# A conditioned S5 block on one Trainium2 core: C's table matmul, Lambda's turn, w1's low part, and the order of statistics and gelus

## The chip, the cores and the metric

The kernel runs on 1 core of one Trainium2 chip. The metric is the device time of one execution in microseconds (us). Engines are named as in the profile: PE (TensorE), DVE (VectorE), ACT (ScalarE), POOL (GpSimd), SP (SyncE).

## What is computed

A block of a state-space model with conditioning. The batch is 128, the sequence 32 steps, the width D = 128, the state P = 32 complex numbers, the hidden layer 512.

```python
mod = t @ Wm + bm
shift_a, scale_a, gate_a, shift_ff, scale_ff, gate_ff = jnp.split(mod, 6, axis=-1)
y_mod = _ln(y) * (1 + scale_a[:, None]) + shift_a[:, None]
a_y = _s5(y_mod, Lam_re, Lam_im, B_re, B_im, C_re, C_im, D_diag, log_step)
y = y + gate_a[:, None] * a_y
cond = t @ Wc + bc
scale_c, shift_c = jnp.split(cond, 2, axis=-1)
y_norm = _ln(y) * (1 + scale_c[:, None]) + shift_c[:, None]
y_mod = y_norm * (1 + scale_ff[:, None]) + shift_ff[:, None]
h = jax.nn.gelu(y_mod @ W1 + b1)
ff_y = h @ W2 + b2
return y + gate_ff[:, None] * ff_y
```

`_ln` is a layer norm over the width, and `_s5` the recurrence x[l] = Lam_bar x[l-1] + B_bar u[l] with the output 2 Re(C x) + D u, where Lam_bar = exp(Lam exp(log_step)) and B_bar = ((Lam_bar - 1) / Lam) B.

## The kernel before

The 32 steps are cut into 8 chunks of 4; a chunk is a tile of 128 (batch) by 512 (4 steps of 128). The engines run five lists of instructions written out by hand, which meet in semaphores alone, so each engine does its work in exactly the order of the code.

**The chunk's way.** VectorE takes the statistics of x (`raw_stats_of`, then `mean_var_of`, L446 and L453), GpSimd makes 1/sqrt(var + eps) and the bias of the normalisation of them (`rstd_of(0, c)`, four small operations, L280 to L291, of which the power, L286, is the long one), ScalarE normalises (`norm1`, L774). TensorE turns the result (`turn_n`, L875), VectorE scales it into uT (`scale_input`, L586). TensorE then takes the states two steps at a time: `state_inputs` (L926, L927, and for a later chunk the first carry) and `state_carried` (L911) which multiplies the earlier state by the carry matrices; VectorE adds a constant and puts the states in z (`state`, L594). `state_outputs` (L948 for the first two chunks, L954 after them) multiplies by C's table, VectorE multiplies by the gate and adds the skip term (`gate_state`, `add_state`, L602 to L612), and y1 is there. From chunk 2 on the skip term comes from GpSimd: `shift_x` (L301), `scale_skip` (L309) and `add_skip` (L318), each 128x512.

The second half begins with the statistics of y1 and `rstd_of(1, c)`. For chunks 2 to 6 ScalarE normalises (`norm2`, L784), VectorE scales (`scale_w`, L620), GpSimd shifts (`shift_w`, L354), and w is there; for chunks 0, 1 and 7 VectorE does it alone (`scale_direct_w`, `shift_direct_w`, L632 and L644). TensorE turns w (`turn_w`, L875), ScalarE copies it out as v_hi (`high_v`, L793), VectorE makes the rest v_lo (`low_v`, L653), and each `hidden` (L991 to L995) is a group of three matmuls: w1_lo with v_hi, w1_hi with v_hi, w1_hi with v_lo. w1_hi is a copy of w1 rounded by ScalarE, w1_lo = w1 - w1_hi, which VectorE makes in `low_w1` (L572). Chunk 0 uses w1 whole (L988). ScalarE applies gelu (L799), and `feed_forward` (L1026) multiplies by w2, four parts f to a chunk. VectorE adds the result to y1 (`add_ff`) and SP stores it.

**The turns.** Each engine's list has a prologue, then a loop over i. In turn i TensorE does chunk i's `hidden` and `feed_forward`, in between the states of chunk i + 2, and turns w of chunk i + 1 and n of chunk i + 3. What stands ahead of the loop, from the first `hidden` on, is called turn 0 here. In turn i GpSimd does `scale_skip` and `add_skip` of chunk i + 2 (from i = 2 on), `shift_w(i + 1)`, `shift_x(i + 3)`, `rstd_of(0, i + 4)` and `rstd_of(1, i + 2)`. ScalarE does two gelus, `norm2(i + 1)`, `norm1(i + 3)`, two gelus and `high_v(i + 1)`; from i = 4 on the second gelu comes behind `norm2`:

```python
gelu(0, i)
if i <= 3:
    gelu(1, i)
if i + 1 < NC - 1:
    norm2(i + 1)
if i >= 4:
    gelu(1, i)
```

**The prologue.** TensorE runs warm-up matmuls on ones (`warm`, L879), turns cond, turns Lambda's and log_step's rows into columns by matmuls with a single 1 (L1037, L1042), and makes the modulation. VectorE computes Lam_bar from the columns, with chunk 0's statistics in between. C's table for `state_outputs` is `q_table` times C (L1074); ScalarE copies it into `cT_pair`.

The code around it, with the lines of the profile:

## Time and profile before

| | us |
|---|---|
| median of 3 runs | 105.9 (105.88 to 106.42) |
| the profiled execution, its own time | 104.86 |
| its span, first to last instruction | 103.1 |

| engine | busy us | share of the span |
|---|---|---|
| PE (TensorE) | 97.5 | 95% |
| DVE (VectorE) | 77.2 | 75% |
| POOL (GpSimd) | 65.0 | 63% |
| ACT (ScalarE) | 54.4 | 53% |

Times of single instructions count from the start of the span. A matmul's end is modelled by the profiler, so on TensorE the distance between starts tells more than the busy time. A float32 matmul of 128 columns is two instructions (passes); a transposition is one.

### The profile page before, as it was taken

How to read it: one execution, taken by the hardware profiler on the slowest of the kernel's cores; microseconds unless marked ns; L12 is line 12 of the kernel's file. 1: busy time of each engine (PE TensorE's matmuls, PEld its weight loads, DVE VectorE, ACT ScalarE, POOL GpSimd, SP SyncE). 2: the span in 40 equal slices, each digit the busy share in tenths (PEclk: the TensorE clock that was granted, in tenths of full speed). 3: DMA queues.
4: the chain of work that ended last, by engine and by line, in shares of the span. 5: the costliest groups of instructions: out<-in, count | busy, mean ns of one | idle time of the engine just before them, and what ended most of it. 6: DMA issues, size and time to landing. Idle time of an engine off the chain costs nothing.

```text
span 103.1 us, 2061 instructions
## 1 busy us (share of the span) xinstructions
PE 97.5 (95%) x667; PEld 84.1 (82%) x667; DVE 77.2 (75%) x301; ACT 54.4 (53%) x121; POOL 65.0 (63%) x118
## 2 busy tenths in 40 slices
PE   5999899999999999979999999998999999999990
PEld 5887488986777989678978897987898989888880
DVE  5299987998997999999495968957695489807072
ACT  0604927992565252873955495459537352373600
POOL 2975497648594998799979887896959604000000
PEclk9999999999999999999999999999999999999999
DMA  1678980000000000200200020011001100020202
GB/s 31 142 230 244 283 327 20 6 3 3 0 0 0 0 6 3 102 0 0 102 0 6 0 102 0 0 42 66 0 0 56 45 0 0 10 102 0 102 25 76
DMA packets 4537, 5.51 MB, mean 53 GB/s; under 512 B 872, under 2 KB 2350, under 8 KB 4527
## 3 DMA queue, kind: packets, MB, share of 16 engines
q1 hardware_dynamic: 4108, 5.18, 15.3%
q10 hardware_dynamic: 290, 0.20, 0.7%
q8 instruction: 5, 0.08, 0.3%
q14 instruction: 6, 0.04, 0.1%
q0 software_dynamic: 128, 0.00, 0.1%
HBM read 3.29 MB, written 2.10 MB: 52 GB/s over the span
## 4 chain that ended last, share of the span: by engine, by line
PE 53%; POOL 20%; DVE 11%; ACT 6%; DMA 3%; issue 3%; SPq 2%; POOLq 0%; DVEq 0%; ACTq 0%
PE p_y L1026 17%; POOL rstd L286 6%; PE p_t L875 5%; PE p_h L991 5%; PE p_h L995 4%; PE p_h L992 4%; DMA x_sb<-in_x_dram 3%; ACT n L784 3%; POOL x_shifted L301 3%; POOL w L354 2%; POOL skip L318 2%; POOL skip_part L309 2%; PE p_bc L926 2%; PE p_bc L911 2%; DVE raw_stats L446 2%
## 5 line engine op out<-in xcount | busy, mean ns | idle before, releaser
L799 ACT ACTIVATE h<-p_h,b_col 128x512 f32<-128x512 f32 x32 | 21.6, 686 | 26.7 <-PE p_h L995 23.5
L1026 PE MATMUL p_y<-w_sb,h 128*128 128x128 f32 x232 | 30.8, 277 | 0.4 <-ACT h L799 0.3
L1026 PEld LDWEIGHTS p_y<-w_sb,h 128*128 128x128 f32 x232 | 28.2, 192 | 1.6 <-ACT h L799 1.3
L286 POOL TENSOR_TENSOR rstd<-var_eps,minus_half 128x4 f32<-128x4 f32 x16 | 16.7, 1045 | 0.2
L774 ACT ACTIVATE n<-x_sb,norm_bias,rstd 128x128 f32<-128x128 f32 x32 | 13.2, 488 | 1.6 <-POOL norm_bias L291 1.6
L991 PE MATMUL p_h<-v_hi,w_lo 128*128 128x512 f32 x28 | 12.3, 440 | 0.0
L992 PE MATMUL p_h<-v_hi,w_hi 128*128 128x512 f32 x28 | 11.0, 394 | 0.0
L995 PE MATMUL p_h<-v_lo,w_hi 128*128 128x512 f32 x28 | 11.0, 394 | 0.0
L784 ACT ACTIVATE n<-y,norm_bias,rstd 128x128 f32<-128x128 f32 x20 | 8.2, 483 | 2.3 <-POOL norm_bias L291 2.3
L280 POOL TENSOR_SCALAR var_eps<-mean_var 128x4 f32<-128x4 f32 x16 | 3.7, 232 | 8.5 <-DVE mean_var L453 7.8
L318 POOL TENSOR_TENSOR skip<-skip_part,x_shifted 128x512 f32<-128x512 f32 x6 | 7.6, 1271 | 2.1 <-DVE w L644 1.3
L354 POOL TENSOR_TENSOR w<-w_part,shift 128x512 f32<-128x512 f32 x5 | 6.4, 1279 | 3.4 <-DVE w_part L620 3.4
L594 DVE TENSOR_TENSOR z<-p_bc,shift_state 128x128 f32<-128x128 f32 x15 | 4.3, 285 | 5.4 <-PE p_bc L927 3.2
L301 POOL TENSOR_TENSOR x_shifted<-x_sb,skip_shift 128x512 f32<-128x512 f32 x6 | 8.1, 1357 | 0.1
L653 DVE TENSOR_TENSOR v_lo<-p_t,v_hi 128x512 fp32r<-128x512 f32 x7 | 4.8, 685 | 4.0 <-ACT v_hi L793 4.0
L602 DVE TENSOR_TENSOR p_bc<-p_bc,gate_a 128x512 f32<-128x512 f32 x8 | 5.5, 692 | 3.0 <-PE p_bc L954 2.4
L309 POOL TENSOR_TENSOR skip_part<-n,skip_scale 128x512 f32<-128x512 f32 x6 | 7.6, 1274 | 0.0
L446 DVE BATCH_NORM_STATS2 raw_stats<-x_sb 128x6 f32<-128x128 f32 x32 | 7.3, 278 | 0.1
L446 DVE BATCH_NORM_STATS2 raw_stats<-y 128x6 f32<-128x128 f32 x32 | 7.0, 281 | 0.3
L995 PEld LDWEIGHTS p_h<-v_lo,w_hi 128*128 128x128 f32 x28 | 5.3, 188 | 1.3
L453 DVE BATCH_NORM_AGGREGATE mean_var<-raw_stats 128x2 f32<-128x6 f32 x64 | 6.0, 155 | 0.4
L991 PEld LDWEIGHTS p_h<-v_hi,w_lo 128*128 128x128 f32 x28 | 5.3, 189 | 1.2
(223 smaller groups left out, 201.2 us busy)
## 6 DMA issues: line engine op xcount, KB each, us to landing
x_sb<-in_x_dram SPq DMA_DIRECT2D x8, 256.0 KB, 5.4
out_dram<-y SPq DMA_DIRECT2D x7, 256.0 KB, 2.0
w_sb<-in_L_cond_W_dram SPq DMA_DIRECT2D x2, 256.0 KB, 4.9
wmod<-in_L_cond_Wm_dram SPq DMA_DIRECT2D x1, 256.0 KB, 3.6
out_dram<-y SPq DMA_DIRECT2D x4, 64.0 KB, 1.6
wmod<-in_L_cond_Wm_dram ACTq DMA_DIRECT2D x1, 128.0 KB, 2.3
wmod<-in_L_cond_Wc_dram SPq DMA_DIRECT2D x1, 128.0 KB, 3.9
cond_sb<-in_cond_dram ACTq DMA_DIRECT2D x1, 64.0 KB, 1.9
```

Source lines behind the costliest of these rows:

```text
L286: pool.tensor_tensor(rstd[k][:, c, :], var_eps[k][:, c, :], minus_half[:, :], ALU.pow) \
L301: pool.tensor_tensor(steps(x_shifted[:, s, :]), steps(x_sb[:, c, :]), over_steps(skip_shift), ALU.add) \
L309: pool.tensor_tensor(steps(skip_part[:, s, :]), steps(n1[:, c % 4, :]), over_steps(skip_scale), ALU.mult) \
L318: pool.tensor_tensor(skip[:, s, :], skip_part[:, s, :], x_shifted[:, s, :], ALU.add) \
L446: ins = dve.bn_stats(raw_stats[k][:, c, j, :], src[:, c, j * D:(j + 1) * D])
L774: nc.scalar.activation(n1[:, c % 4, at], x_sb[:, c, at], ACT.Identity, bias=norm_bias[0][:, c, j:j + 1], scale=rstd[0][:, c, j:j + 1]) \
L784: ins = nc.scalar.activation(n2[:, c % RING, at], y1[:, c, at], ACT.Identity, bias=norm_bias[1][:, c, j:j + 1], scale=rstd[1][:, c, j:j + 1])
L799: nc.scalar.activation(h[:, c % 2, f, :], p_h[f % 2][:, :], ACT.Gelu_apprx_tanh, bias=b1_col[:, f:f + 1]).then_inc(h_ready, 1)
L991: pe.matmul(p_h[f % 2][:, :], w1_lo[:, tile], hi, start=True, stop=False)
L992: pe.matmul(p_h[f % 2][:, :], w1_hi[:, tile], hi, start=False, stop=False)
L995: pe.matmul(p_h[f % 2][:, :], w1_hi[:, tile], lo, start=False, stop=True).then_inc(w1_done, 1)
L1026: ins = pe.matmul(ff_bank[:, j * D:(j + 1) * D], h[:, c % 2, f, j * NB:(j + 1) * NB], w2_sb[:, f, :], start=False, stop=ends)
```

## The change

Seven pieces. (1) C's table matmul goes ahead of `state_carried(0)` on TensorE. (2) log_step has a row of its own, and Lambda's two parts lie in two partitions, so one transposition turns both in place of two matmuls of two passes each; it stands between the first two modulation matmuls. Of the three warm-up matmuls behind log_step one stays, one is moved behind the modulation by feature, and one goes. (3) `low_w1` moves from VectorE to GpSimd, between `shift_x(2)` and `rstd_of(0, 3)`. (4) From turn 4 on ScalarE does both gelus ahead of `norm2`. (5) Chunk 4's statistics are taken in turn 0: on VectorE two steps ahead of `shift_direct_w(1)` and two behind `scale_input(3)`, and `state(2, 1)` ahead of them; on GpSimd `rstd_of(0, 4)` behind `add_skip(2)`; on ScalarE `norm1(4)` ahead of the loop, before the gelus of turn 1; on TensorE in turn 1 `turn_n(4)` and `feed_forward(2, 1)` ahead of `turn_w(2)`. (6) On TensorE in turn 2 `turn_w(3)` is now ahead of `feed_forward(2, 2)`, as in the later turns. (7) On GpSimd `rstd_of(1, i + 2)` is ahead of `rstd_of(0, i + 4)` in each turn, and `rstd_of(1, 2)` ahead of `add_skip(3)`; on VectorE `scale_w` comes behind both `state` operations in all turns.

```diff
+            low_w1()
             rstd_of(0, 3)
             scale_skip(2)
             rstd_of(1, 1)
             pool.wait_ge(w_ready, 2)
             add_skip(2)
+            rstd_of(0, 4)
             shift_x(3)
             scale_skip(3)
+            rstd_of(1, 2)
             add_skip(3)
-            rstd_of(1, 2)
-            rstd_of(0, 4)
...
+                if i + 2 < NC:
+                    rstd_of(1, i + 2)
                 if i + 4 < NC:
                     rstd_of(0, i + 4)
-                if i + 2 < NC:
-                    rstd_of(1, i + 2)
...
             scale_direct_w(1)
+            state(2, 1)
+            raw_stats_of(0, 4, [0, 1])
             shift_direct_w(1)
-            state(2, 1)
             scale_input(3)
-            low_w1()
+            raw_stats_of(0, 4, [2, 3])
+            mean1(4)
             low_v(1)
...
-            raw1(4)
-            mean1(4)
             state(3, 0)
...
             high_v(1)
+            norm1(4)
             for i in range(1, NC):
                 gelu(0, i)
-                if i <= 3:
-                    gelu(1, i)
+                gelu(1, i)
                 if i + 1 < NC - 1:
                     norm2(i + 1)
-                if i >= 4:
-                    gelu(1, i)
-                if i + 3 < NC:
+                if i >= 2 and i + 3 < NC:
                     norm1(i + 3)
...
-            warm(p_c, 3)
-            pe.wait_ge(lam_landed, 32)
-            for k in range(2):
-                last = pe.matmul(p_t2[:, k:k + 1], lam_rows[:, k, :, :].rearrange("o g p -> o (g p)"),
-                                 ones[0:1, 0:1], start=True, stop=True)
-            last.then_inc(lam_in_psum, 1)
+            warm(p_c, 1)
             pe.wait_ge(condT_ready, 1)
             pe.wait_ge(wmod_a_landed, 16)
             modulation_by_feature(p_y[0][:, 0:NB], 0)
+            pe.wait_ge(lam_landed, 32)
+            turn(p_t2[:, 0:2], lam_rows[:, :, :].rearrange("k g p -> k (g p)"), 2).then_inc(lam_in_psum, 1)
             modulation_by_feature(p_y[0][:, NB:2 * NB], D).then_inc(modT_in_psum, 1)
+            warm(p_c, 1)
...
             state_inputs(0)
-            state_carried(0)
             pe.wait_ge(cT_plain_ready, 1)
             pe.wait_ge(q_table_ready, 1)
             pe.matmul(p_y[0][:, 2 * D:3 * D], q_table[:, :, :].rearrange("k g p -> k (g p)"), cT[:, :],
                       start=True, stop=True).then_inc(cT_in_psum, 1)
+            state_carried(0)
...
-                if i == 2:
+                if i == 1:
+                    turn_n(i + 3)
                     feed_forward(2, i)
                     turn_w(i + 1)
                 else:
                     turn_w(i + 1)
                     feed_forward(2, i)
-                if i + 3 < NC:
+                if i >= 2 and i + 3 < NC:
                     turn_n(i + 3)
                 feed_forward(3, i)
```

The order on the engines at three places. First TensorE at the first carry, before (L911 is the carry, L1074 C's table, L948 `state_outputs(0)`):

```order
L926 MATMUL p_bc<-uT,bT 128x128
L927 MATMUL p_bc<-uT,bT_odd 128x128
L911 MATMUL p_bc<-z,carry 128x128
L1074 MATMUL p_y<-cT,q_table 128x128
L971 MATMUL p_bc<-d_diag,uT 128x128 x3
L948 MATMUL p_bc<-cT_pair,z 128x256 x2
```

and of the change (its lines are two or more less; L909 is the carry):

```order
L924 MATMUL p_bc<-uT,bT 128x128
L925 MATMUL p_bc<-uT,bT_odd 128x128
L1069 MATMUL p_y<-cT,q_table 128x128
L909 MATMUL p_bc<-z,carry 128x128
L969 MATMUL p_bc<-d_diag,uT 128x128 x3
L946 MATMUL p_bc<-cT_pair,z 128x256 x2
```

The table's matmul and the carry have changed places; what follows is the same.

Second GpSimd from `add_skip(2)` to the end of turn 0, before (a 1 at a name's end is the first normalisation, here chunk 4's, a 2 the second, here chunk 2's):

```order
L318 TENSOR_TENSOR skip<-skip_part,x_shifted 128x512
L301 TENSOR_TENSOR x_shifted<-x_sb,skip_shift 128x512
L309 TENSOR_TENSOR skip_part<-n1,skip_scale 128x512
L318 TENSOR_TENSOR skip<-skip_part,x_shifted 128x512
L280 TENSOR_SCALAR var_eps2<-mean_var2 128x4
L284 TENSOR_SCALAR neg_mean2<-mean_var2 128x4
L286 TENSOR_TENSOR rstd2<-var_eps2,minus_half 128x4
L291 TENSOR_TENSOR norm_bias2<-neg_mean2,rstd2 128x4
L280 TENSOR_SCALAR var_eps1<-mean_var1 128x4
L284 TENSOR_SCALAR neg_mean1<-mean_var1 128x4
L286 TENSOR_TENSOR rstd1<-var_eps1,minus_half 128x4
L291 TENSOR_TENSOR norm_bias1<-neg_mean1,rstd1 128x4
```

and of the change:

```order
L319 TENSOR_TENSOR skip<-skip_part,x_shifted 128x512
L281 TENSOR_SCALAR var_eps1<-mean_var1 128x4
L285 TENSOR_SCALAR neg_mean1<-mean_var1 128x4
L287 TENSOR_TENSOR rstd1<-var_eps1,minus_half 128x4
L292 TENSOR_TENSOR norm_bias1<-neg_mean1,rstd1 128x4
L302 TENSOR_TENSOR x_shifted<-x_sb,skip_shift 128x512
L310 TENSOR_TENSOR skip_part<-n1,skip_scale 128x512
L281 TENSOR_SCALAR var_eps2<-mean_var2 128x4
L285 TENSOR_SCALAR neg_mean2<-mean_var2 128x4
L287 TENSOR_TENSOR rstd2<-var_eps2,minus_half 128x4
L292 TENSOR_TENSOR norm_bias2<-neg_mean2,rstd2 128x4
L319 TENSOR_TENSOR skip<-skip_part,x_shifted 128x512
```

Chunk 4's four operations moved from the end to behind `add_skip(2)`, and `add_skip(3)` moved from ahead of chunk 2's to the end. Behind both pieces comes `shift_w(2)`.

Third TensorE at the end of turn 1, before (L875 with w is `turn_w(2)`, with n `turn_n(4)`; L1026 is a `feed_forward`):

```order
L995 MATMUL p_h<-v_lo,w_hi 128x512
L875 MATMUL p_t<-ident,w 128x128 x4
L1026 MATMUL p_y<-w_sb,h 128x128 x4
L875 MATMUL p_t<-ident,n 128x128 x4
L1026 MATMUL p_y<-w_sb,h 128x128 x4
L991 MATMUL p_h<-v_hi,w_lo 128x512
```

and of the change:

```order
L993 MATMUL p_h<-v_lo,w_hi 128x512
L873 MATMUL p_t<-ident,n 128x128 x4
L1024 MATMUL p_y<-w_sb,h 128x128 x4
L873 MATMUL p_t<-ident,w 128x128 x4
L1024 MATMUL p_y<-w_sb,h 128x128 x4
L989 MATMUL p_h<-v_hi,w_lo 128x512
```

The two transpositions have changed places around `feed_forward(2, 1)`.

## Rows read from the trace of the kernel before

**Rows 1.** The page: busy us, share of the span and instructions of each engine
```profile
PE 97.5 (95%) x667; PEld 84.1 (82%) x667; DVE 77.2 (75%) x301; ACT 54.4 (53%) x121; POOL 65.0 (63%) x118
```

**Rows 2.** Timeline of PE, turns 1, 2, 4: start, us, operation [idle before <-releaser]
```profile
43.28 0.40 PE L995 MATMUL p_h<-v_lo,w_hi 128*128 128x512 f32 x1
44.43 0.65 PE L875 MATMUL p_t<-ident,w 128*128 128x128 f32 x4 [0.76 <-POOL w L354]
...
46.30 1.06 PE L1026 MATMUL p_y<-w_sb,h 128*128 128x128 f32 x8
...
53.96 0.40 PE L995 MATMUL p_h<-v_lo,w_hi 128*128 128x512 f32 x1
54.44 1.16 PE L1026 MATMUL p_y<-w_sb,h 128*128 128x128 f32 x8
...
70.47 0.39 PE L911 MATMUL p_bc<-z,carry 128*128 128x128 f32 x2
71.15 1.16 PE L1026 MATMUL p_y<-w_sb,h 128*128 128x128 f32 x8 [0.29 <-ACT h L799]
```

**Rows 3.** Timeline of PE at the first carry
```profile
14.63 0.39 PE L927 MATMUL p_bc<-uT,bT_odd 128*128 128x128 f32 x2
15.12 0.46 PE L911 MATMUL p_bc<-z,carry 128*128 128x128 f32 x2
15.51 0.48 PE L1074 MATMUL p_y<-cT,q_table 64*128 64x128 f32 x2
15.93 0.94 PE L971 MATMUL p_bc<-d_diag,uT 128*128 128x128 f32 x6
16.76 1.10 PE L948 MATMUL p_bc<-cT_pair,z 128*128 128x256 f32 x4
```

**Rows 4.** Timelines of ACT and PE: chunk 1's normalisation and state inputs
```profile
18.14 1.65 ACT L774 ACTIVATE n<-x_sb,norm_bias,rstd 128x128 f32<-128x128 f32 x4
...
21.28 0.49 PE L926 MATMUL p_bc<-uT,bT 128*128 128x128 f32 x2 [0.20 <-DVE uT L586]
```

**Rows 5.** Timelines of POOL, DVE and PE in turn 0
```profile
27.24 0.23 POOL L280 TENSOR_SCALAR var_eps<-mean_var 128x4 f32<-128x4 f32 x1 [0.97 <-DVE mean_var L453]
...
31.95 1.14 DVE L644 SCALAR_TENSOR_TENSOR w<-w_part,rstd,shift 128x128 f32<-128x128 f32 x4 [0.74 <-POOL rstd L286]
...
33.40 0.60 PE L875 MATMUL p_t<-ident,w 128*128 128x128 f32 x4
...
33.80 1.19 DVE L572 TENSOR_TENSOR w_lo<-w_sb,w_hi 128x512 fp32r<-128x512 f32 x1
...
34.40 1.72 POOL L301 TENSOR_TENSOR x_shifted<-x_sb,skip_shift 128x512 f32<-128x512 f32 x1
```

**Rows 6.** The chain that ended last, in order of time: start, us, what
```profile
38.79 0.20 POOL var_eps L280
...
42.29 0.74 DVE w_part L620
43.10 1.29 POOL w L354
```

**Rows 7.** Timelines of DVE and POOL in turn 2
```profile
45.64 0.38 DVE L453 BATCH_NORM_AGGREGATE mean_var<-raw_stats 128x2 f32<-128x6 f32 x4
...
49.39 1.27 POOL L309 TENSOR_TENSOR skip_part<-n,skip_scale 128x512 f32<-128x512 f32 x1
50.80 1.27 POOL L318 TENSOR_TENSOR skip<-skip_part,x_shifted 128x512 f32<-128x512 f32 x1
...
51.47 1.15 DVE L620 TENSOR_TENSOR w_part<-n,scale 128x512 f32<-128x512 f32 x1
...
52.77 1.30 POOL L354 TENSOR_TENSOR w<-w_part,shift 128x512 f32<-128x512 f32 x1 [0.69 <-DVE w_part L620]
```

**Rows 8.** Timelines of POOL and PE in turn 4: w(5) and its transposition
```profile
72.13 1.28 POOL L354 TENSOR_TENSOR w<-w_part,shift 128x512 f32<-128x512 f32 x1 [0.69 <-DVE w_part L620]
...
74.38 0.60 PE L875 MATMUL p_t<-ident,w 128*128 128x128 f32 x4
```

More of the change, by code:

```diff
@@ L99, in conditioned_s5_block @@
         gate_ff = sb("gate_ff", [NB, D])
-        lam_rows = sb("lam_rows", [1, 3, 4, P])
+        log_step_row = sb("log_step_row", [1, 4, P])
+        lam_rows = sb("lam_rows", [2, 4, P])
         lam = sb("lam", [128, 3])
@@ L226, in load_x, with load_row @@
                   .then_inc(x_landed[c], 16)
-            def load_lam(source, k, landed):
-                sp.dma_start(lam_rows[:, k, :, :], source.rearrange("(o g p) -> o g p", o=1, g=1)
-                             .broadcast_to([1, 4, P])).then_inc(landed, 16)
-            load_lam(log_step, 2, log_step_landed)
-            load_lam(Lam_im, 1, lam_landed)
-            load_lam(Lam_re, 0, lam_landed)
+            def load_row(row, source, landed):
+                sp.dma_start(row, source.rearrange("(o g p) -> o g p", o=1, g=1).broadcast_to([1, 4, P])) \
+                  .then_inc(landed, 16)
+            load_row(log_step_row[:, :, :], log_step, log_step_landed)
+            load_row(lam_rows[1:2, :, :], Lam_im, lam_landed)
+            load_row(lam_rows[0:1, :, :], Lam_re, lam_landed)
             load_x(0)
@@ L355, in shift_w, with low_w1 @@
                     .then_inc(w_ready, 1)
+            def low_w1():
+                pool.wait_ge(w1_hi_ready, 1)
+                pool.tensor_tensor(w1_lo[:, :], w1_sb[:, :], w1_hi[:, :].bitcast(F32), ALU.subtract) \
+                    .then_inc(w1_split, 1)
             def skip_tables():
@@ L568, in multiply_by_q @@
                                          c_q[0:R, 0:1], other_q[:, :, :], ALU.mult, ALU.add).then_inc(q_table_ready, 1)
-            def low_w1():
-                dve.wait_ge(w1_hi_ready, 1)
-                dve.tensor_tensor(w1_lo[:, :], w1_sb[:, :], w1_hi[:, :].bitcast(F32), ALU.subtract) \
-                   .then_inc(w1_split, 1)
             def split_b2():
@@ L740, in _ @@
                     state(i + 2, 0)
-                if i + 1 < NC - 1 and i not in (2, 3):
-                    scale_w(i + 1)
                 if i >= 2 and i + 2 < NC:
                     state(i + 2, 1)
-                if i in (2, 3):
+                if i + 1 < NC - 1:
                     scale_w(i + 1)
@@ L1036, in _ @@
             pe.wait_ge(log_step_landed, 16)
-            pe.matmul(p_t1[:, 2:3], lam_rows[:, 2, :, :].rearrange("o g p -> o (g p)"), ones[0:1, 0:1],
+            pe.matmul(p_t1[:, 2:3], log_step_row[:, :, :].rearrange("o g p -> o (g p)"), ones[0:1, 0:1],
                       start=True, stop=True).then_inc(lam_in_psum, 1)
-            warm(p_c, 3)
-            pe.wait_ge(lam_landed, 32)
-            for k in range(2):
-                last = pe.matmul(p_t2[:, k:k + 1], lam_rows[:, k, :, :].rearrange("o g p -> o (g p)"),
-                                 ones[0:1, 0:1], start=True, stop=True)
-            last.then_inc(lam_in_psum, 1)
+            warm(p_c, 1)
             pe.wait_ge(condT_ready, 1)
```

## The prediction

> **What bounds the kernel now.** I read the busy shares first. TensorE (PE) is busy for 95% of the span [rows 1], but its ends are modelled, so next I read starts on its timeline: how much later than its usual step does each matmul begin? From the first state inputs on it runs almost without a break, and what is left are waits with a name [rows 2]. In turn 1 the transposition of w(2) begins at 44.43, 1.15 us after a matmul that otherwise steps on in 0.23 (as the three of a `hidden` do): 0.92 us lost to GpSimd's `shift_w`. In turn 2 `feed_forward` begins 0.48 after a matmul of the same kind: 0.24 lost to a gelu. In turn 4 it begins 0.68 after a pair that steps in 0.22: 0.45 lost to a gelu that stands behind `norm2` on ScalarE (ACT). One more wait is in the prologue, at the first carry [rows 3]. That is some 1.6 us in turns 1 to 4, and all that the change can win there. Third, I read the rows of GpSimd (POOL), to see whether it could deliver earlier. It is idle for 0.69 us in turn 2, just ahead of `shift_w(3)` [rows 7], and for little else: it is nearly as full as TensorE, though its busy share is only 63%, since it has nothing left to do in the last turns.
>
> Times below are on the clock of the profiled execution, which took 104.86 us, 1.0 less than the median of 105.9; I carry the difference over to the median.
>
> **The prologue.** Lambda's turn becomes one pass in place of four, and of the three warm-up matmuls behind log_step one stays, one moves and one goes. All of it lies ahead of the first state inputs, which wait for chunk 0's normalisation and not for TensorE, so I put it at 0.
>
> **C's table ahead of the first carry.** TensorE's last state input begins its second pass 0.11 after 14.63, and the carry begins at 15.12, so 0.26 us are a wait for z(0,0) [rows 3]. The table's matmul takes 0.42 (15.51 to 15.93), and its first pass comes 0.2 after the matmul ahead of it, as now. So it fills the wait and overruns it: 14.74 + 0.2 + 0.42 = 15.36, and the carry is 0.25 late. `state_outputs(0)`, now at 16.76, comes about 0.4 earlier, since the table no longer stands between. But the late carry makes z(0,1) late, behind it on VectorE (DVE) mean1(1), then GpSimd's `rstd_of(0, 1)`, and ACT's n1(1), which now runs from 18.14 to 19.79 [rows 4], all by 0.25. At present 1.49 us lie between n1(1)'s end and the state input that uses it, at 21.28; part of that is VectorE's own queue ahead of uT(1), which comes 0.4 earlier with `state_outputs`. Between the 0.25 lost and the 0.4 won, TensorE gets uT(1) a little earlier. **Lead 0.1 us**; the ends are 0 (all of the gain lost to n1(1)) and the 0.4 of `state_outputs`.
>
> **w1's low part on GpSimd.** It fits into the 0.97 us that GpSimd waits for chunk 3's statistics [rows 5]. No row shows this operation there. The lower end is 1.27, what the additions of 128x512 from two SBUF operands take alone; the upper end is 1.72, the longest of that shape, which ran beside this very subtraction on VectorE. I take 1.27, as in that stretch VectorE has only PSUM operands and statistics. The Trainium skill (GPSIMD Engine Reference, Performance versus the Vector engine) measures such operations at 1.96 times VectorE's time; from the 0.74 that VectorE's `scale_w` takes [rows 6] this would be an estimate of 1.45, and the sum below would be 0.18 us worse.
>
> 1.27 against 0.97 with the lead of 0.1 leaves `rstd_of(0, 3)` about 0.25 late, and `rstd_of(1, 1)` behind it in the same queue too. VectorE waits for that one already (0.74 at 31.95), so w(1) ends at 33.35 in place of 33.09. TensorE would reach its transposition at 33.3 and waits 0.1: the lead is spent. VectorE loses the 1.19 of the subtraction and does chunk 4's statistics instead; its `low_v(1)`, and after it y1(2) and their statistics, stay where they are.
>
> **Turn 1.** GpSimd's `add_skip(2)` waits for w(1) and begins at 33.4. Behind it now stand `rstd_of(0, 4)` (0.25 of waiting for its statistics, then 1.8), `shift_x(3)` 1.25 and `scale_skip(3)` 1.35, and only then `rstd_of(1, 2)`: 33.4 + 1.25 + 0.25 + 1.8 + 1.25 + 1.35 = 39.3, where it begins at 38.79 now. So the chain to w(2) [rows 6] (statistics, `norm2`, `scale_w`, `shift_w`) is 0.5 late and ends at 43.10 + 0.5 + 1.28 = 44.9. Yet TensorE loses less: it does the transposition of n(4) and a `feed_forward` first. 1.87 us lie between the starts of `turn_w` and of the last `feed_forward` of that turn [rows 2], for 16 passes of 128 columns; 12 of them now stand ahead of w(2) and take 1.4. TensorE is free at 43.51 and wants w(2) at 44.9: almost no wait, and 0.9 us ahead behind it. The next `hidden` needs the copies of v, which come from VectorE behind statistics that are 0.5 late as well; that leaves a **lead of 0.5**. The gelus of turn 1 now stand behind `norm1(4)`, which waits for `rstd_of(0, 4)` until 36.7: 1.65 and 0.7 more, so the first ends at 39.0. Should a `feed_forward` wait for it, that wait comes out of the ones behind it, at w(2) and at v, so I cost it at nothing.
>
> **Turn 2** decides. The statistics of chunk 3 end at 46.02 [rows 7], now 0.5 later. GpSimd used to do `rstd_of(0, 5)` while it waited for them; now it waits, and then does both. From 46.6, two of 1.9 and 1.8 make `scale_skip(4)` begin at 50.3, where it begins at 49.39: 0.9 late. VectorE's `scale_w(3)` follows TensorE's carry and comes at about 51.0, inside that `scale_skip`. What happens then the rows show: `scale_w(3)` takes 1.15 beside `add_skip(4)`, against 0.74 at 42.29 [rows 6], and ends 0.55 after `add_skip` does. The two take turns. The Trainium skill (SBUF — State Buffer, SBUF: two separate sides) says that the port pair shared by the two engines is an exclusive lock, also for a VectorE operation with two SBUF inputs; the trace agrees with these numbers. Without it w(3) would come 0.45 earlier.
>
> So `scale_w(3)` runs from 51.57 to 52.1, `add_skip(4)` behind it to 53.35, and `shift_w(3)` to 54.6, against 54.07 now. The changed order asks for w(3) ahead of the `feed_forward`: TensorE, there at 53.7, waits until 54.65 and reaches the last `feed_forward` of the turn 16 passes later, at about 56.4, where it is 54.44 + 1.87 = 56.31 now. The lead of 0.5 and the 0.24 of the gelu are gone: **0.1 behind**.
>
> **Turns 3 to 5.** In turn 4 the gelu is there in time: 0.45 won. But GpSimd is still 0.8 late, as its 0.69 of idle time goes into waiting for the port: w(5) ends at 72.13 + 1.28 + 0.8 = 74.2 [rows 8], and TensorE wants it at 74.38 + 0.1 - 0.45 = 74.03. It waits 0.2. What is left, 0.1 - 0.45 + 0.2, is a gain of 0.15; with 0.05 of the same kind in turn 5 **the sum is -0.2 us**: 104.65 for the profiled execution, 105.7 for the median. The middle forecast is thus that GpSimd takes back what the new orders win.
>
> **Rivals.** *GpSimd delivers in time.* If w(3) comes at 54.2 (`scale_w` does not get between the two skip operations, or the chain is 0.4 shorter than my sum), turn 2 keeps 0.3, turn 4 all of 0.45, turn 5 its 0.05: -0.8, or 105.1. With no wait at w(3) at all it is 1.4: 104.5. For it speaks that the wait of 0.92 is the largest row and is reordered away whatever GpSimd does; against it, that GpSimd's queue gets 1.27 more and a later start of each `rstd` that TensorE waits for. Chance 0.32.
>
> *The subtraction is dear on GpSimd.* Each 0.1 over 1.27 makes `rstd_of(1, 1)`, w(1) and the statistics of chunk 4 0.1 later, and from there all of turns 1 and 2. At 1.72 the sum is +0.25, at twice 1.27 it is +1.07: 107.0. It is slower than now by over 0.5 from 2.0 us on. Against it: every row of this shape there is between 1.27 and 1.72. Chance 0.13.
>
> *The late carry is not won back.* If uT(1) is not earlier and turn 0 loses its 0.1 to w(1), all of the rest moves 0.1: 105.8. This is inside the forecast's own case, which has 0.55.
>
> **Numbers.** A measurement of this kernel tells about 0.5%, or 0.53 us, from no change. The forecast's own range is 105.3 to 106.2 (the 0 to 0.4 of the carry, and the 0.16 to 0.45 of the subtraction). With the first rival it reaches down to 104.7, which leaves out only the case without any wait, and with the second up to 106.4. Faster by over 0.5%: the first rival and a little of the middle, 0.36. Slower: most of the second rival and the edge of the middle, 0.17. Within: 0.47.
>
> **What would show it.** In the changed profile: TensorE's wait in turn 1 shrinks to under 0.2; a new one of about 0.9 stands at the transposition of w(3) in turn 2; the gelu's wait of turn 4 is gone and a shorter one is at w(5); the subtraction reads 1.27 on GpSimd; `scale_skip(4)` begins about 0.9 later than now. If TensorE passes w(3) without a wait, my sum of GpSimd's queue is wrong, and the gain is the first rival's.

## The result and the profile of the changed kernel

| | before | changed |
|---|---|---|
| median of 4 runs, us | 106.12 (105.88 to 106.42) | 104.56 (104.53 to 105.11) |
| the profiled execution, its own time, us | 104.86 | 104.53 |
| its span, us | 103.1 | 102.8 |

The ratio is 0.986, with an interval of 0.982 to 0.991: faster by 1.4%, and 0.14 us below the low end of the prediction (105.7, 104.7 to 106.4). Yet the two profiled executions differ by only 0.33 us, where the prediction said 0.2. The large part of the gain is one that the two profiles don't show. Ratios leave out the executions that are over 1.5% above the fastest of the same kernel; the medians and ranges given below hold all of them.

The busy shares of the changed kernel say as little as before [rows 1]:

```profile
PE 97.7 (95%) x662; PEld 84.1 (82%) x662; DVE 76.6 (74%) x300; ACT 54.4 (53%) x121; POOL 66.1 (64%) x119
```

Next TensorE's timeline (start, us, operation, and in brackets the idle time ahead of it and who ended it), from C's table on; it answers to [rows 2, 3]. L909 is the carry, L1069 C's table, L873 a transposition, L1024 a `feed_forward`, L989 to L993 a `hidden`:

```profile
14.78 0.48 PE L1069 MATMUL p_y<-cT,q_table 64*128 64x128 f32 x2
15.20 0.49 PE L909 MATMUL p_bc<-z,carry 128*128 128x128 f32 x2
...
16.19 1.03 PE L946 MATMUL p_bc<-cT_pair,z 128*128 128x256 f32 x4
...
43.33 0.60 PE L873 MATMUL p_t<-ident,n 128*128 128x128 f32 x4
...
44.70 0.65 PE L873 MATMUL p_t<-ident,w 128*128 128x128 f32 x4
45.19 1.06 PE L1024 MATMUL p_y<-w_sb,h 128*128 128x128 f32 x8
...
46.91 0.50 PE L993 MATMUL p_h<-v_lo,w_hi 128*128 128x512 f32 x1 [0.16 <-DVE v_lo L655]
...
53.31 0.40 PE L993 MATMUL p_h<-v_lo,w_hi 128*128 128x512 f32 x1
54.32 0.66 PE L873 MATMUL p_t<-ident,w 128*128 128x128 f32 x4 [0.61 <-POOL w L355]
...
56.14 1.06 PE L1024 MATMUL p_y<-w_sb,h 128*128 128x128 f32 x8
...
70.38 0.39 PE L909 MATMUL p_bc<-z,carry 128*128 128x128 f32 x2
70.60 1.06 PE L1024 MATMUL p_y<-w_sb,h 128*128 128x128 f32 x8
...
73.50 0.40 PE L993 MATMUL p_h<-v_lo,w_hi 128*128 128x512 f32 x1
74.04 0.66 PE L873 MATMUL p_t<-ident,w 128*128 128x128 f32 x4
```

The carry comes 0.08 late, `state_outputs(0)` 0.57 early. The first state input itself begins 0.17 earlier in this profile (13.79 against 13.96), so counted from there the carry is 0.25 late and `state_outputs(0)` 0.40 early, as forecast. In turn 1 the wait of 0.92 is gone: `turn_w(2)` steps on behind the `feed_forward`, and the last `feed_forward` of the turn, at 45.19, is 1.11 earlier than it was. Some of that goes at once, to v_lo at 46.91. In turn 2 the starts at 53.31 and 54.32 are 1.01 apart, 0.78 more than the usual 0.23: TensorE waits for w(3). The `feed_forward` at 56.14 is only 0.17 earlier than before. The two places in the kernel before, for comparison:

```profile
47.67 0.40 PE L995 MATMUL p_h<-v_lo,w_hi 128*128 128x512 f32 x1
...
56.31 1.06 PE L1026 MATMUL p_y<-w_sb,h 128*128 128x128 f32 x8
```

In turn 4 the gelu's wait is gone (0.22 from 70.38 to 70.60), and 0.31 are lost to w(5) at 74.04.

The rows of GpSimd, with VectorE's `scale_w(3)` last, answer to [rows 5, 7]:

```profile
26.01 1.32 POOL L360 TENSOR_TENSOR w_lo<-w_sb,w_hi 128x512 fp32r<-128x512 f32 x1
27.30 0.23 POOL L281 TENSOR_SCALAR var_eps<-mean_var 128x4 f32<-128x4 f32 x1
...
39.05 0.23 POOL L281 TENSOR_SCALAR var_eps<-mean_var 128x4 f32<-128x4 f32 x1
...
50.04 1.28 POOL L310 TENSOR_TENSOR skip_part<-n,skip_scale 128x512 f32<-128x512 f32 x1
51.47 1.55 POOL L319 TENSOR_TENSOR skip<-skip_part,x_shifted 128x512 f32<-128x512 f32 x1
52.98 1.28 POOL L355 TENSOR_TENSOR w<-w_part,shift 128x512 f32<-128x512 f32 x1
...
50.82 1.06 DVE L622 TENSOR_TENSOR w_part<-n,scale 128x512 f32<-128x512 f32 x1
```

The subtraction takes 1.32 on GpSimd, and `rstd_of(0, 3)` behind it is 0.06 late (0.23 counted from the first state input). `scale_skip(4)` begins at 50.04, 0.65 later than before (0.82 so counted). `scale_w(3)` takes 1.06, between the 0.74 of `scale_w(2)` and its own 1.15 before [rows 6, 7]; it ends 0.56 after `scale_skip(4)` does, and `add_skip(4)` beside it takes 1.55 in place of 1.27.

### The profile page after: what moved, and what is told of

It reads as the page before. It is cut to its first block, busy times and chain, and to the rows that moved or that the text cites. A ratio compares the mean times of both kernels' runs of the same rounds, so it can differ in the third digit from the quotient of the medians.

```text
span 102.8 us, 2051 instructions
## 1 busy us (share of the span) xinstructions
PE 97.7 (95%) x662; PEld 84.1 (82%) x662; DVE 76.6 (74%) x300; ACT 54.4 (53%) x121; POOL 66.1 (64%) x119
## 4 chain that ended last, share of the span: by engine, by line
PE 48%; POOL 24%; DVE 14%; issue 5%; ACT 5%; POOLq 0%; DVEq 0%
PE p_y L1024 16%; POOL rstd L287 8%; PE p_h L989 5%; PE p_t L873 5%; PE p_h L993 4%; PE p_h L990 4%; POOL skip_part L310 4%; ACT n L774 3%; POOL w L355 3%; POOL x_shifted L302 2%; PE p_bc L877 2%; DVE w_part L622 2%; DVE w L646 2%; DVE raw_stats L453 2%; POOL var_eps L281 2%
## 5 line engine op out<-in xcount | busy, mean ns | idle before, releaser
L1024 PE MATMUL p_y<-w_sb,h 128*128 128x128 f32 x232 | 30.5, 276 | 0.0
L1024 PEld LDWEIGHTS p_y<-w_sb,h 128*128 128x128 f32 x232 | 28.2, 192 | 0.6 <-ACT h L799 0.3
L989 PE MATMUL p_h<-v_hi,w_lo 128*128 128x512 f32 x28 | 12.3, 441 | 0.0
L993 PE MATMUL p_h<-v_lo,w_hi 128*128 128x512 f32 x28 | 11.1, 398 | 0.2 <-DVE v_lo L655 0.2
L993 PEld LDWEIGHTS p_h<-v_lo,w_hi 128*128 128x128 f32 x28 | 5.3, 188 | 1.8 <-DVE v_lo L655 0.6
L989 PEld LDWEIGHTS p_h<-v_hi,w_lo 128*128 128x128 f32 x28 | 5.3, 189 | 1.2
```

What stands on the lines that cost most here:

```text
L989: pe.matmul(p_h[f % 2][:, :], w1_lo[:, tile], hi, start=True, stop=False)
L993: pe.matmul(p_h[f % 2][:, :], w1_hi[:, tile], lo, start=False, stop=True).then_inc(w1_done, 1)
L1024: ins = pe.matmul(ff_bank[:, j * D:(j + 1) * D], h[:, c % 2, f, j * NB:(j + 1) * NB], w2_sb[:, f, :], start=False, stop=ends)
```

## Experiments: where the large part comes from

The first theory (A): the profiled execution of the kernel before, 1.0 us under all of its timed runs, lacked something that those have, most likely a late start of TensorE's full clock, and the prologue's matmuls then set the pace. The rival (B): the gain lies in the reordered turns. A later rival (C): Lambda's rows land late in some executions, and TensorE waits for them. Rivals D, E and B2 are named in the expectations further down.

**The kernel before, unchanged, once more.**

> The kernel before, once more and unchanged, to see the span and the granted clock of each of its runs. Theory A (the 1.0 us between its profiled execution of 104.86 us and its median of 105.9 is a stretch that the profiled execution did not have, most likely a later start of TensorE's full clock, which puts the prologue's matmuls on the path): median 105.9 to 106.3, spans of 104.1 to 104.6 and a mean granted clock below 1.00; a profile that ends near 106 shows the first state inputs waiting for TensorE's own prologue. Theory B (the profiled execution was a rare early one and the loss lies in the turns): the same median, but in a profile near 106 the prologue is as in the one of 104.86 and a named wait in turns 1 to 5 is longer by 1 us.

Its 12 executions fall in two groups: six at 104.80 to 104.98, six at 105.52 to 107.15. All 159 executions of this kernel that ran beside these experiments do the same: 53 lie at 104.73 to 105.18, none between 105.18 and 105.52, 106 at 105.52 to 107.16; the median is 105.9. Eighteen of these 106 stand apart, at 106.96 to 107.16, and they alone of the 159 read a mean clock below 1.000 (0.998 or 0.999). Of the changed kernel, 16 executions lie at 104.53 to 105.26, median 104.80. The profile came out at 104.84 again. This run alone names no cause: its median, 105.25, is under what both theories said, and A's clock below 1.00 missed, since the mean clock reads 1.000 in both groups, for all of its executions but the two at 107.00 and 107.15. The traces show why that figure tells little here: where they record the granted clock, the record begins with its rise, and what lies ahead is not counted.

**Piece 2 alone**, on the kernel before:

```diff
-            warm(p_c, 3)
-            pe.wait_ge(lam_landed, 32)
-            for k in range(2):
-                last = pe.matmul(p_t2[:, k:k + 1], ...)
+            warm(p_c, 1)
             modulation_by_feature(p_y[0][:, 0:NB], 0)
+            turn(p_t2[:, 0:2], lam_rows...)
             modulation_by_feature(p_y[0][:, NB:2 * NB], D)
+            warm(p_c, 1)
```

> The kernel before with piece 2 of the change alone (Lambda's parts turned in one pass, one warm-up matmul less and one moved). Theory A: it gains the 0.9 to 1.3 us that the orders do not explain, 104.8 to 105.2 us, and its runs agree with its profile within 0.3. Theory B (the gain of the medians lies in the turns): no difference that can be measured, 105.8 to 106.3.

Measured 104.84 (six executions, 104.71 to 105.07), ratio 0.990 (0.986 to 0.994). This is A's outcome: the upper group is gone. Had piece 2 done nothing, six executions out of the lower third would be a chance of about 1 in 700.

**All but piece 2:** the same diff backwards, on the changed kernel.

> The changed kernel with the prologue of the kernel before (piece 2 undone, all other pieces kept). Theory A: it falls back by 0.9 to 1.3 us, to 105.5 to 105.8, and keeps 0.2 to 0.4 of the gain. Theory B: it keeps all of the gain, 104.5 to 104.7.

Measured 105.52, in two groups again: five executions at 104.53 to 104.74, seven at 105.40 to 106.79. B falls: without piece 2 the upper group is back. The lower group's median is 104.58, 0.28 below that of the kernel before (104.86), which is about what the orders are worth.

**Later start of TensorE's work.** Both kernels without the five warm-up matmuls at the very start:

```diff
             pe.wait_ge(ones_ready, 1)
-            warm(p_c, 5)
             pe.wait_ge(ident_ready, 1)
```

> The kernel before without the five warm-up matmuls at its very start, so that TensorE begins 2.3 us later. Theory A (the spread of the kernel before comes from the moment at which TensorE's full clock begins; its prologue of matmuls is then on the path): the full clock begins late in every execution, the first transposition of n1(0) begins after 12.5 us instead of 11.05, and the median is 106.0 to 107, with hardly an execution under 105.2. Theory C (the spread comes from Lambda's rows, which land late in some executions, and TensorE waits for them ahead of the modulation): the same two clusters as the kernel before, median 105.9 plus at most 0.3.

> The changed kernel without the same five warm-up matmuls. Theory A: its prologue has one warm-up matmul (two passes of 0.21 us at the half clock) and three Lambda passes less ahead of the states, about 1.0 us at the half clock, so it stays within 0.3 to 0.7 us of the changed kernel: 104.8 to 105.3, and some 1.0 to 1.3 us below the kernel before in the same dress. Theory C: as the changed kernel, 104.5 to 104.7.

The kernel before: 105.77 (105.10 to 106.27, only one execution of 12 under 105.2). The changed one: 104.76 (104.55 to 105.41). The medians are 1.0 apart, as A said, though both are a little under its numbers. The first of these gave what the kernel before itself had not: a profile of a late execution, 105.99. First the chain that ended last in the kernel before (start, us, what), in its profiled execution of 104.86:

```profile
2.84 3.40 DMA x_sb<-in_x_dram
...
10.50 1.66 ACT n L774 x4
...
12.21 0.33 PE p_t L875
...
14.13 0.22 PE p_t L926 x2
```

and the same of the run without the first warm-ups:

```profile
2.75 0.45 PE p_bc L875
...
3.72 1.58 PE p_bc L879 x6
5.30 0.94 PE p_t L1041 x4
...
10.80 0.30 PE p_y L875
...
13.26 0.44 PE p_t L875 x4
```

In the first the chain to the first state input is chunk 0's: x lands, statistics, `rstd`, ScalarE's n1(0) at 10.50, its transposition. In the second it is TensorE's own list: warm-ups at L879, Lambda at L1041, modulation, and so on to the transposition of n1(0) at 13.26, without one wait from 2.75 on. (The chain's starts on TensorE are up to 0.2 later than the timeline's.) ScalarE's n1(0) itself is pushed as well, to 11.52: it stands in ScalarE's queue behind two copies of B's parts that TensorE turns, at 8.76 in the kernel before and at 10.73 here. The clock shows in TensorE's timeline of the same run, in the starts of matmuls of 128 columns (two passes each):

```profile
6.76 0.63 PE L889 MATMUL p_y<-ones,rows 128*128 128x128 f32 x2
7.18 0.63 PE L887 MATMUL p_y<-condT,wmod 128*128 128x128 f32 x2
7.61 0.64 PE L889 MATMUL p_y<-ones,rows 128*128 128x128 f32 x2
...
14.80 0.39 PE L1068 MATMUL p_h<-shift1T,bT 128*128 128x128 f32 x2
15.03 0.39 PE L926 MATMUL p_t<-uT,bT 128*128 128x128 f32 x2
15.25 0.39 PE L927 MATMUL p_t<-uT,bT_odd 128*128 128x128 f32 x2
```

At 6.76, 7.18 and 7.61 they are 0.43 apart, at 14.80, 15.03 and 15.25 it is 0.22: the passes are twice as long, which reads as the lower of the two levels (1.2 GHz) until about 11 us and the higher (2.4) after it. In the kernel before the passes are short from about 5.8 us on, in its second profile from about 5. The profile's clock figures read full in all of these. But most of the traces record the moment from which the full clock was granted, and it agrees with the passes: 5.80 in the kernel before, 4.95 in its second profile.

The profiles of the two prologues side by side, in us from the start of the span: from when the full clock is on record (a dash where the trace has no record), when B's parts are turned, when the first state input begins, the span as the trace holds it, and the difference of the last two.

| kernel | full clock from | B turned | first state input | span | from there to the end |
|---|---|---|---|---|---|
| before, second profile | 4.95 | 8.40 | 13.90 | 103.10 | 89.20 |
| before | 5.80 | 8.76 | 13.96 | 103.12 | 89.16 |
| before, Lambda in one pass | 7.85 | 9.27 | 13.87 | 103.05 | 89.18 |
| before, piece 2 | 9.79 | 10.02 | 14.13 | 103.30 | 89.17 |
| before, 1 warm-up for 3 | 9.76 | 10.16 | 14.27 | 103.47 | 89.20 |
| before, no first warm-ups | - | 10.73 | 15.03 | 104.26 | 89.23 |
| changed, without piece 2 | 5.30 | 8.52 | 13.95 | 102.95 | 89.00 |
| changed | 7.78 | 9.02 | 13.79 | 102.80 | 89.01 |
| changed, no first warm-ups | 8.36 | 9.23 | 13.82 | 102.85 | 89.03 |
| changed, second profile | - | 9.95 | 14.06 | 103.06 | 89.00 |

From the first state input on the profiled executions of the same orders take the same time, to 0.07: 89.16 to 89.23 before, 89.00 to 89.03 changed. What differs between them lies ahead of it. ScalarE's n1(0) begins at 10.3 to 10.5 where nothing of TensorE's holds it, and 0.69 after the turn of B's parts where that is late (10.71 and 10.85 in the fourth and fifth row; 11.52 in the sixth, 0.79 after it). So in these rows the prologue is free up to a turn at about 9.7, and what is later than that is paid in full.

**The two halves of piece 2.** One warm-up matmul for three (`warm(p_c, 3)` becomes `warm(p_c, 1)`, nothing else), and Lambda in one pass at the old place:

```diff
             warm(p_c, 3)
             pe.wait_ge(lam_landed, 32)
-            for k in range(2):
-                last = pe.matmul(p_t2[:, k:k + 1], ...)
+            turn(p_t2[:, 0:2], lam_rows...)
```

> The kernel before with one warm-up matmul behind log_step in place of three, Lambda's four passes as they were. Theory A: four passes of 0.21 us less where the clock comes late, so the median falls by 0.5 to 0.9, to 105.0 to 105.4, and the spread shrinks. Theory C (TensorE waits there for Lambda's rows anyway): 105.8 to 106.1, with the same spread.

> The kernel before with Lambda's two parts turned in one pass in place of four, at the old place and behind the same three warm-up matmuls. Theory A: three passes less of 0.13 us (full clock) to 0.26 us (half), so the median falls by 0.4 to 0.8, to 105.1 to 105.5. Theory C (the wait for the rows stays where it was): 105.8 to 106.1.

105.36 (104.73 to 106.18) and 105.23 (104.78 to 105.81), beside 105.97 for the kernel before on the same chip. Both medians are in A's range and below C's. Each half shortens the upper group and neither removes it: no execution of the 12 of either lies over 106.2, where 16 of the 35 of the kernel before on that chip do (a chance of about 1 in 1500 for each, had it done nothing). The ratios, 0.999 (0.994 to 1.004) and 0.996 (0.992 to 1.001), leave out most of those long executions and do not tell either half from no change. What speaks against C most is the profile of the first, an execution of 105.20 with the full clock from 9.76 on: Lambda's passes (L1042) and the modulation follow one another without a wait for Lambda's rows.

```profile
5.00 1.01 PE L1042 MATMUL p_t<-ones,lam_rows 1*128 1x1 f32 x4
5.93 0.80 PE L887 MATMUL p_y<-condT,wmod 128*128 128x128 f32 x2
```

The chain above has none either. Two warm-up matmuls are 0.86 at the low clock (0.43 each) and three of Lambda's four passes 0.7 (0.94 for four in the chain above).

**The changed kernel once more, and without its last two warm-ups.**

> The changed kernel once more, unchanged, beside the others of this call. Theory A: 104.5 to 104.7, with some executions near 105.1, where the full clock comes latest; no execution over 105.5.

> The changed kernel without the two warm-up matmuls that it kept behind log_step. Theory A (what is left of the spread is the prologue at the late full clock): four passes of 0.21 us less there, so no execution waits for TensorE's prologue any more, median 104.5 to 104.6, highest under 104.9. Rival E (the warm-ups bring the full clock forward, so without them it comes later still): median 104.8 to 105.3 and a spread that is no smaller. Rival B2 (the spread comes from the turns): as the changed kernel, median 104.84, 104.56 to 105.26.

104.84 (104.56 to 105.26) and 104.73 (104.57 to 105.83). The first median is 0.14 above what A said, and no execution is over 105.5; in its profile the passes are long until about 9.6 us and the first state input comes 0.27 later than in the profile above, as the span does (0.26). The second is unclear: A's numbers missed (11 of 12 executions are at or under 105.30 and one is at 105.83), and the median is that of the changed kernel within the noise. What was left of the spread is too small to tell A from E or B2 by it; against B2 stands that in the profiles of these orders the part behind the first state input is the same, 88.97 to 89.03.

## Experiments: the orders in the turns

**Turn 2 in the old order** (piece 6 undone, on the changed kernel):

```diff
+                elif i == 2:
+                    feed_forward(2, i)
+                    turn_w(i + 1)
```

> The changed kernel with piece 6 undone: in turn 2 TensorE does the feed-forward of part 2 ahead of the transposition of w(3), as before. In the changed kernel's trace TensorE loses 0.78 us there waiting for w(3). If that wait lies on the path and nothing else is late behind it: 0.5 to 0.7 us less than the changed kernel, 103.9 to 104.1. If GpSimd sets the end (w(5) in turn 4 comes no earlier): the 0.78 are paid again at w(4) and w(5), 104.4 to 104.6. Both theories on the prologue expect the same of this run.

Measured 104.96 (104.59 to 105.29); the part from the first state input on is 89.0, as in the changed kernel. TensorE's timeline there:

```profile
53.59 0.40 PE L993 MATMUL p_h<-v_lo,w_hi 128*128 128x512 f32 x1
54.06 1.16 PE L1024 MATMUL p_y<-w_sb,h 128*128 128x128 f32 x8
...
63.61 0.40 PE L993 MATMUL p_h<-v_lo,w_hi 128*128 128x512 f32 x1
64.29 0.66 PE L873 MATMUL p_t<-ident,w 128*128 128x128 f32 x4 [0.29 <-POOL w L355]
```

The 0.78 are gone, and in their place stand 0.24 for the gelu at 54.06 and 0.45 for w(4) at 64.29. This is the second outcome in kind: GpSimd delivers at its own pace, and TensorE waits here or one turn later. The time is 0.36 above its numbers, which had been counted from the changed kernel's 104.56; beside its second median, 104.84, there is no difference to be measured.

**The subtraction back on VectorE**, behind `scale_input(3)`, all else as changed.

> The changed kernel with w1's low part back on VectorE, behind scale_input(3) as in the kernel before, and chunk 4's statistics kept in turn 0. The prediction's sum: VectorE has 1.2 us more ahead of low_v(1) and y1(2), and GpSimd gains nothing, since its 1.32 for the subtraction lay where it waited: 0.3 to 0.9 us above the changed kernel, 104.8 to 105.5. Rival (the subtraction on GpSimd is what delays its queue through turn 2): 0.2 to 0.5 below it, 104.1 to 104.4.

Measured 105.75 (105.64 to 106.25), 0.9 above the changed kernel on the same chip: the first outcome, at the upper end of its 0.3 to 0.9. VectorE's, ScalarE's and TensorE's rows show the way:

```profile
33.62 1.38 DVE L573 TENSOR_TENSOR w_lo<-w_sb,w_hi 128x512 fp32r<-128x512 f32 x1
...
35.73 0.66 DVE L654 TENSOR_TENSOR v_lo<-p_t,v_hi 128x512 fp32r<-128x512 f32 x1
...
37.84 1.65 ACT L774 ACTIVATE n<-x_sb,norm_bias,rstd 128x128 f32<-128x128 f32 x4 [3.22 <-POOL norm_bias L292]
...
40.11 1.16 PE L1024 MATMUL p_y<-w_sb,h 128*128 128x128 f32 x8 [0.75 <-ACT h L799]
```

`low_v(1)` is 1.2 later than in the changed kernel (34.52), chunk 4's statistics late ahead of it, so `norm1(4)` ends after 39.4 on ScalarE, the gelus of turn 1 stand behind it, and TensorE waits 0.75 for one at 40.11. So pieces 3 and 5 go together: the statistics have room on VectorE because the subtraction left.

**`shift_w` ahead of `add_skip`** on GpSimd, with the two `rstd` as changed, and in the old order:

```diff
                     scale_skip(i + 2)
-                    add_skip(i + 2)
                 if i + 1 < NC - 1:
                     shift_w(i + 1)
+                if i >= 2 and i + 2 < NC:
+                    add_skip(i + 2)
```

> The changed kernel with GpSimd's shift_w(i + 1) ahead of add_skip(i + 2) in turns 2 to 5, so that w does not stand behind an addition that VectorE's scale_w has to take turns with. Theory A with GpSimd as what sets the turns: w(3) comes some 1.2 us earlier (TensorE's loss of 0.78 us in turn 2 goes) and so does w(5) (0.31 in turn 4), while the skip terms come 1.3 to 2.3 us later and have that much room: 103.5 to 103.9. Rival D (the skip term is as urgent as w, since VectorE's y1 and the statistics of the next chunk stand behind it): the wait moves to the next w, 104.5 to 105.2.

> As the run with shift_w ahead of add_skip, and the order of the two rstd of a turn as in the kernel before (chunk i + 4's first). Where GpSimd waits 0.4 to 0.5 us for the statistics of y1 in the changed kernel, it now does the other rstd. Theory A: at least as fast as that run, 103.4 to 103.9. Rival D: the statistics that it puts first are late by less, so 104.2 to 104.8.

106.14 and 106.17, 1.3 above the changed kernel: a miss for A, and rival D's direction, though by more than D's numbers. TensorE's and VectorE's timelines of the first in turn 2:

```profile
53.54 0.60 PE L874 MATMUL p_t<-ident,w 128*128 128x128 f32 x4
...
56.44 0.40 PE L991 MATMUL p_h<-v_hi,w_hi 128*128 128x512 f32 x1
57.23 0.50 PE L994 MATMUL p_h<-v_lo,w_hi 128*128 128x512 f32 x1 [0.39 <-DVE v_lo L656]
...
54.58 0.69 DVE L615 TENSOR_TENSOR y<-p_bc,skip 128x512 f32<-128x512 f32 x1 [1.70 <-POOL skip L319]
...
56.51 0.66 DVE L656 TENSOR_TENSOR v_lo<-p_t,v_hi 128x512 fp32r<-128x512 f32 x1
```

TensorE gets w(3) at 53.54 without a wait, but `add_state(4)` on VectorE is 1.5 later, and v_lo stands behind it and its statistics until 56.51: TensorE loses 0.56 (57.23 less 56.44, less 0.23) there, and about as much in each later turn.

**`low_v` ahead of the statistics** on VectorE: with `shift_w` ahead and the old `rstd` order (first), the same without the last warm-ups (second), and on the changed kernel alone (third):

```diff
                     add_state(i + 2)
+                if i + 1 < NC:
+                    low_v(i + 1)
+                if i + 2 < NC:
                     raw2(i + 2)
                     mean2(i + 2)
-                if i + 1 < NC:
-                    low_v(i + 1)
```

> The run with shift_w ahead of add_skip and chunk i + 4's rstd first, and on VectorE low_v(i + 1) between add_state(i + 2) and its statistics. In the trace with shift_w ahead, TensorE waits for w nowhere and loses 0.4 to 0.6 us in each of turns 2 to 6 to v_lo, which stands 1.5 us behind the late add_state and its statistics. If that order on VectorE is the cause, those go: 1.5 to 2.2 us less, 103.7 to 104.4. If GpSimd's lateness is (the skip term), the statistics are now later still and the wait goes to w: 105.0 to 106.0.

> The last run's orders, and no warm-up matmuls behind log_step: the two effects lie in different stretches and should add up, 0.2 to 0.3 us below the median of that run, with a smaller spread.

> The changed kernel with VectorE's low_v(i + 1) ahead of the statistics of y1(i + 2), and nothing else. In the changed kernel TensorE waits 0.32 us for v_lo in turn 1 and nowhere else, so at most that is won and the statistics come 0.7 us later in each turn, behind which GpSimd's rstd and then w stand: between 0.3 less and 0.5 more than the changed kernel, 104.4 to 105.2; under 104.5 would say that VectorE's order sets the turns, over 104.9 that GpSimd's queue does.

105.02, 104.78 and 110.04. The first takes back 1.15 of the 1.3, so VectorE's order was most of the cause there, though the gain is under the 1.5 that was expected and the time lies at the lower edge of the other outcome's range. The second is 0.24 below the first, as expected, but its spread is no smaller (0.81 against 0.75), and so small a difference is not clear of noise. The third was a bad miss, 5 us. Rows of GpSimd, VectorE and TensorE:

```profile
48.14 0.23 POOL L281 TENSOR_SCALAR var_eps<-mean_var 128x4 f32<-128x4 f32 x1 [2.11 <-DVE mean_var L460]
...
59.59 0.24 POOL L281 TENSOR_SCALAR var_eps<-mean_var 128x4 f32<-128x4 f32 x1 [2.17 <-DVE mean_var L460]
...
57.62 0.69 DVE L655 TENSOR_TENSOR v_lo<-p_t,v_hi 128x512 fp32r<-128x512 f32 x1 [1.93 <-ACT v_hi L794]
...
56.24 0.66 PE L874 MATMUL p_t<-ident,w 128*128 128x128 f32 x4 [1.64 <-POOL w L355]
```

`low_v(3)` waits for w(3), and now the statistics of y1(4) wait for `low_v(3)`; GpSimd idles over 2 us for them and is late with the next w. What had been two chains side by side is one loop, at 11.5 us a turn (56.24 to 67.78) in place of 9.7 to 10.0. I had counted the 0.7 of `low_v`, and not what it waits for.

**The best of these orders**, `low_v` early from turn 2 on only, with and without the last warm-ups:

> The run with shift_w ahead and low_v ahead of the statistics, but in turn 1 low_v(2) behind the statistics again. In that run's trace TensorE loses 0.50 us in turn 1 to uT(4), 0.16 to v_lo and 0.19 at a carry, in the changed kernel 0.32 at the same place. If these waits are on the path to the end, 0.4 to 0.5 us less than that run: 104.1 to 104.6. If GpSimd's queue sets the end all the same, no difference: 104.6 to 105.1.

> The same orders without the two warm-up matmuls behind log_step. Theory A on the prologue: 0.1 to 0.3 us below the run before it, 104.0 to 104.5, and no execution over 105.0. Rival E (without warm-ups the full clock comes later still): no gain or 0.1 to 0.3 above it.

104.65 (104.46 to 105.22) and 104.66 (104.50 to 105.12). The first lies between its two outcomes. From the first state input on both take 88.95, under 0.1 less than the changed kernel; that is under what a measurement can tell, so no version here is shown to beat it. Without warm-ups the transposition of n1(0) began at 12.46, with them at 12.35, though four passes fewer stand ahead of it: the full clock is on record from 10.87 on. That speaks for rival E, but the other two profiles without these warm-ups have it at 9.20 and 9.55, and those with them between 5.02 and about 10.1; E is not shown.

## Why the prediction was wrong, step by step

- **The step that failed: "All of it lies ahead of the first state inputs, which wait for chunk 0's normalisation and not for TensorE, so I put it at 0."** This was so in the profiled execution, whose full clock began early, and by the times in about a third of all executions (53 of 159). With it fell the sentence "I carry the difference over to the median": most of the 1.0 us between that execution and the median was the prologue that I had put at 0. Piece 2 alone is worth 1.0% (0.6 to 1.4%), and without it the upper group is back. That the clock is what makes the kernel before's executions late is argued, since no profile caught it in one, but an estimate from the rows fits. Where the clock rises late, the turn of B's parts moves by half of what the rise moves by (9.02 at a rise of 7.78, 10.02 at 9.79), as what is pushed behind the rise takes half the time. From its 8.76 at 5.80 the kernel before would turn them at 8.76 + 3.99/2 = 10.76 with a rise at 9.79, 0.74 later than the run with piece 2 alone. Its first state input would come at 14.13 + 0.74 = 14.87 and, with 89.2 behind it and 1.7 between span and time, it would take 105.8. Rises from 9.2 to 11.2 would give 105.5 to 106.5, which is where all of the upper group but the eighteen executions near 107 lies; the late rises on record are at 9.20 to 10.87.
- **The sign was in the rows.** All three runs shown lay 1.0 to 1.6 above the profiled execution; I named the difference and did not ask what it was made of.
- **C's table, lead 0.1:** n1(1)'s state input comes at 21.06, 0.22 earlier, but 0.17 of that is there at the first state input already: 0.05.
- **The subtraction, 1.27:** 1.32. The estimate from the Trainium skill (GPSIMD Engine Reference, Performance versus the Vector engine) was 1.45; the run shows less. On TensorE w(1) is turned at 33.21, 0.19 earlier than before, and 0.17 of that is the first state input's: the lead is spent, as said. `rstd_of(0, 3)` is 0.23 late on the same footing (said 0.25).
- **Turn 1, a lead of 0.5:** 0.76 at v_lo (46.91 against 47.67), with 0.17 of it from the prologue: 0.6. `rstd_of(1, 2)` began at 39.05, 39.22 without the 0.17 (said 39.3).
- **Turn 2, 0.1 behind:** level (56.14 against 56.31, less the 0.17). The prediction's own sum is off by 0.1 there: 54.65 + 1.87 is 56.5 and not 56.4, so 0.2 behind. The wait at w(3) is 0.78 (said 0.9) and `scale_skip(4)` began at 50.04, 50.21 without the 0.17 (said 50.3). `scale_w(3)` ended at 51.88 (said 52.1) and `add_skip(4)` at 53.02 (said 53.35): the two engines took turns as said.
- **Turns 3 to 5, 0.15 and 0.05:** the gelu's 0.45 won, 0.31 lost at w(5) (said 0.2). The sum for the turns was -0.2; from the first state input on the two profiles say 89.16 to 89.01, which is -0.15, and the lower groups of executions -0.28.
- **The rivals:** GpSimd did not deliver in time, and the subtraction was not dear. The time fell where the first rival had put it, by another way, so that it agrees with the rival's 104.5 is luck. With the prologue's 1.0 added to the sum of the turns the forecast would have been 104.7.

## What to carry to other kernels

Ask first whether the profiled execution is a typical one: where it lies outside all timed runs, what a stage costs in it is not what it costs in the median, and a stage whose slack is smaller than what executions differ by is on the path in some of them. Here the turn of B's parts had 0.9 us of slack in the profiled execution (8.76 against about 9.7). A stage that "waits for another engine" is free only by the length of that wait, so write the slack down and ask what would use it up. And before moving an instruction ahead of another, count what the moved one waits for, not only how long it takes.

## What the runs showed of the hardware that was not expected

- The moment of TensorE's full clock moves by microseconds between executions: two profiles of the same changed kernel have it at 7.78 (on record) and about 9.6 (by the passes), two of the kernel before at 4.95 and 5.80, and of four other runs with the changed prologue it is on record at 5.02, 5.81, 5.81 and 7.96. The Trainium skill (TensorE: Matmul & The Clock Gate, Part 1: The HAM clock gate) gives a spread of half a microsecond either way from run to run; here the measurement decides, and it is wider.
- Warm-up matmuls that stand ahead of real work take twice as long where the clock is late: 0.43 each, against 0.22 at the full rate. What they cost in the end is less, as long as the rise stays where it is, since they push other work behind it: with two of them gone (0.86 at the low clock) the turn of B's parts came at 10.16, where the estimate above gives 8.76 + (9.76 - 5.80)/2 = 10.74.
- The mean clock of an execution says nothing of a late rise: 1.000 stands beside rises from 4.95 to 9.79. In the two profiles where it is below 1.000 (0.998 in the last run without warm-ups, 0.999 in the first with `shift_w` ahead) the trace records a fall to half the clock 0.32 and 0.21 us before the end of the span.
- Eighteen executions of the kernel before lie at 106.96 to 107.16, above the rest, and they alone read below 1.000. None was caught in a profile; why they take longer stays open.
